# VectorE's sorts without waits for its own last instruction, in a vision block with sorted-feature experts

### Which function is being tuned?

```python
pe = softmax(posembed @ pos_w + pos_b)
y = _moe_mlp(hidden_states, sg_w, su_w, sd_w)
for i in range(16):
    gate_feature = hidden_states * pe[i] @ gate_w + gate_b
    gate_weight, gate_idx = jax.lax.top_k(gate_feature, 96)     # of 192, in sorted order
    gate_weight = jax.nn.softmax(gate_weight, axis=-1)
    gathered = jnp.take_along_axis(hidden_states, gate_idx, axis=-1)
    y = y + _moe_mlp(gathered * gate_weight, eg_w[i], eu_w[i], ed_w[i])
yn = layernorm(y) * ln_g + ln_b
return silu(yn @ m1_w + m1_b) @ m2_w + m2_b
```

### Which lines change?

The counter that orders VectorE's own sort instructions becomes two, one for even and one for odd pairs; each is cleared in the second round of a sort that uses the other. The last round's two FIND_INDEX8 increment `s_so` themselves, so a sort now counts 2. The semaphore `s_gu` goes, with VectorE's wait and increment for it after the first round; at the start ScalarE's third `gate` moves behind the first `exps`.

```diff
-        dch = sem("vector_chain")
+        dchs = [sem("vector_chain0"), sem("vector_chain1")]
-        s_gu = sem("gate_features_used")
             def gate(P, par):
                 act.wait_ge(s_g, P + 1)
-                act.wait_ge(s_gu, P + 1)
             def exps(P, par):
-                act.wait_ge(s_so, P + 1)
+                act.wait_ge(s_so, P * 2 + 2)
...
             gate(1, 1)
-            gate(2, 0)
             act.sem_clear(ach)
             exps(0, 0)
+            gate(2, 0)
...
             def indices(P, par):
-                start(s_so, P + 1)
+                start(s_so, P * 2 + 2)
...
             def link(ins):
                 made[0] += 1
-                ins.then_inc(dch, 1)
-                dve.wait_ge(dch, made[0])
+                ins.then_inc(dchs[chain[0]], 1)
+                dve.wait_ge(dchs[chain[0]], made[0])
             def new_chain():
                 made[0] = 0
-                dve.sem_clear(dch)
+                dve.sem_clear(dchs[chain[0]])
             def sort(P, par, slots):
-                new_chain()
+                chain[0] = par
+                made[0] = 0
                 base = 0
+                dch = dchs[par]
...
+                    last = r == ROUNDS - 1
...
                     for e in range(2):
                         dve.wait_ge(dch, base + 1 + e)
-                        ve.max_index(idx[:, par, e, 8 * r:8 * r + 8], v[e], src[e]).then_inc(dch, 1)
-                    if r < ROUNDS - 1:
+                        ins = ve.max_index(idx[:, par, e, 8 * r:8 * r + 8], v[e], src[e])
+                        ins.then_inc(s_so if last else dch, 1)
+                    if not last:
                         for e in range(2):
-                            ins = ve.match_replace(left[:, e, :], v[e], src[e], LOW).then_inc(dch, 1)
-                        base += 6
-                        if r == 0:
-                            dve.wait_ge(dch, base)
-                            dve.sem_inc(s_gu, 1)
-                    else:
-                        base += 4
-                        dve.wait_ge(dch, base)
-                        dve.sem_inc(s_so, 1)
+                            ve.match_replace(left[:, e, :], v[e], src[e], LOW).then_inc(dch, 1)
+                    base += 2 if last else 6
                     made[0] = base
                     replaced = base
+                    if r == 1:
+                        dve.sem_clear(dchs[1 - par])
...
             chain[0] = 0
             new_chain()
-            dve.sem_inc(s_gu, 2)
             tile_stats(0)
             normalise(0)
+            dve.sem_clear(dchs[0])
             sort(0, 0, {})
```

More of the change, by code:

```diff
@@ L1168, in _ @@
             made = [0]
+            chain = [0]
             def link(ins):
                 made[0] += 1
-                ins.then_inc(dch, 1)
-                dve.wait_ge(dch, made[0])
+                ins.then_inc(dchs[chain[0]], 1)
+                dve.wait_ge(dchs[chain[0]], made[0])
             def new_chain():
                 made[0] = 0
-                dve.sem_clear(dch)
+                dve.sem_clear(dchs[chain[0]])
             def start(s, value):
@@ L1353, in y_normalise @@
                                  ALU.subtract, ALU.mult).then_inc(s_yz, 1)
+            chain[0] = 0
             new_chain()
-            dve.sem_inc(s_gu, 2)
             tile_stats(0)
             normalise(0)
+            dve.sem_clear(dchs[0])
             sort(0, 0, {})
```

### Where does the old version spend its time?

How to read it: one execution, slowest core, us unless ns; L and a number is a source line. 1 busy time by engine, 2 the same in 40 slices (tenths; PEclk the granted TensorE clock), 3 DMA queues, 4 the chain that set the end, 5 groups by cost and what they waited for, 6 DMA issues and landing times. The chain is left out here.

```text
span 21132.7 us, 550866 instructions
## 1 busy us (share of the span) xinstructions
PE 17552.8 (83%) x137040; PEld 9696.9 (46%) x137040; DVE 18357.3 (87%) x95073; ACT 14547.3 (69%) x36439; POOL 9613.0 (45%) x18053
## 2 busy tenths in 40 slices
PE   7888888888888888888888888888888888888888
PEld 5666654444444444444444444444444444444444
DVE  3333359999999999999999999999999999999998
ACT  2222237777777777777777777777777777777777
POOL 0000015555555555555555555555555555555555
PEclk7666668888888888888888888888888888888888
DMA  1000000000000000000000000000000000000000
GB/s 32 17 16 17 16 12 5 5 5 5 5 5 5 5 5 5 5 5 5 5 5 5 5 5 5 5 5 5 5 5 5 5 5 5 5 5 5 5 5 4
DMA packets 520528, 146.68 MB, mean 7 GB/s; under 512 B 439995, under 2 KB 507926, under 8 KB 516694
## 3 DMA queue, kind: packets, MB, share of 16 engines
q1 hardware_dynamic: 516886, 106.31, 2.6%
HBM read 76.98 MB, written 29.20 MB: 5 GB/s over the span
## 5 line engine op out<-in xcount | busy, mean ns | idle before, releaser
L883 ACT ACTIVATE space<-bank,hrow 128x384 f32<-128x384 f32 x12672 | 7102.5, 581 | 411.0 <-PE bank L592 326.2
L1314 DVE FIND_INDEX8 idx<-vals,left 128x8 uint16<-128x192 f32 x17424 | 5918.0, 352 | 0.0
L592 PE MATMUL bank<-ab,spread 128*128 128x192 f16 x25344 | 4700.1, 277 | 1161.7 <-ACT space L883 1093.0
L1311 DVE MAX8 vals<-left 128x8 f32<-128x192 f32 x17424 | 5325.7, 347 | 120.8 <-DVE left L1317 118.4
L1317 DVE MATCH_REPLACE8 left<-vals,left 128x192 f32<-128x192 f32 x15840 | 5309.3, 343 | 0.0
L592 PEld LDWEIGHTS bank<-ab,spread 128*128 128x128 f16 x25344 | 2016.5, 104 | 4730.9 <-ACT space L883 2351.2
L1062 POOL TENSOR_TENSOR space<-space,mask 128x384 f32<-128x384 f32 x3168 | 2884.0, 910 | 2693.4 <-ACT space L889 2693.4
L603 PE MATMUL zbank<-space,xbd 128*32 128x192 f32 x50688 | 3877.7, 383 | 0.7 <-ACT space L883 0.3
L879 ACT ACTIVATE mask<-bank,hrow 128x384 bf16<-128x384 f32 x3168 | 1844.8, 582 | 2088.4 <-PE bank L587 2014.6
L587 PE MATMUL bank<-low,spread_l 128*128 128x192 f16 x12672 | 1885.9, 281 | 1545.4 <-ACT low L870 1210.9
L587 PEld LDWEIGHTS bank<-low,spread_l 128*128 128x128 f16 x12672 | 1140.6, 108 | 2430.9 <-ACT space L883 1756.8
(11 more groups left out here) (158 smaller groups left out, 25752.2 us busy)
## 6 DMA issues: line engine op xcount, KB each, us to landing
space<-in_x SPq DMA_DIRECT2D x64, 594.0 KB, 4.6
xbd<-xn_scratch SPq DMA_DIRECT2D x1584, 6.0 KB, 1.7
h_scratch<-hout SPq DMA_DIRECT2D x64, 148.5 KB
ht<-h_scratch SPq DMA_DIRECT2D x99, 96.0 KB, 1.9
xn_scratch<-xn SPq DMA_DIRECT2D x99, 96.0 KB, 1.7
hres<-h_scratch SPq DMA_DIRECT2D x99, 96.0 KB, 1.9
out<-ot SPq DMA_DIRECT2D x99, 96.0 KB, 1.7
edn<-in_ed_w SPq DMA_DIRECT2D x2, 1152.0 KB
```

What stands on the lines that cost most here:

```text
L592: ins = mm(banks[1 + n % 2][:, i * D:(i + 1) * D], spread[:, g % HALFG, :], ab[:, par, g // HALFG, :, :].rearrange("p e k -> p (e k)"), st ...
L883: af(onehot[:, j, :], src, ACT.Relu, bias=hrow[:, 0:1]).then_inc(s_oh, 1)
L1311: ve.max(v[e], src[e]).then_inc(dch, 1)
L1314: ve.max_index(idx[:, par, e, 8 * r:8 * r + 8], v[e], src[e]).then_inc(dch, 1)
```

### What were the times without the change?

| | |
|---|---|
| median of 3 runs | 21151.03 us |
| the profiled execution, its own time | 21134.59 us |
| its span | 21132.7 us |
| TensorE matmul busy | 17552.8 us, 83% |
| VectorE busy | 18357.3 us, 87% |
| ScalarE busy | 14547.3 us, 69% |
| GpSimd busy | 9613.0 us, 45% |
| FIND_INDEX8 on `left`, L1314 | 5918.0 us, x17424, 352 ns each |
| MAX8 on `left`, L1311 | 5325.7 us, x17424, 347 ns each |
| MATCH_REPLACE8 on `left`, L1317 | 5309.3 us, x15840, 343 ns each |
| TensorE clock granted, mean | 0.828 of full speed |

### Did it help?

New time over old: 0.9652, so faster.

The kernel after takes 20406.78 us (median of four runs, 20403.63 to 20423.96) against 21145.78 us for the kernel before, run beside it: a ratio of 0.9652 with a 95% interval of 0.9639 to 0.9664, or 739 us less. The forecast was 20670 us with a range from 20540 to 20880. Of the executions used further on one was slow (21058.85 us at a mean granted clock of 0.673): the profiled one of the run in which the wait is put late, so its trace is not used.

The account below looks back on a forecast made before the run. VectorE was taken to set the pace, with ScalarE's slack limiting the gain to 626 us. Of 729 us in drains, 610 us were expected saved and four fifths kept, some 480 us, giving 20670 us, range 20540 to 20880.

Parts of the forecast that it names:

- VectorE's idle time is its own, 0.92 us per sort: VectorE's sort start and first round: removing both drains saves (0.59 + 0.09) + (0.15 + 0.09) = 0.92 us, 729 us over 792 sorts.
- The 3.51 us once per tile, at the loop's turn, stay: VectorE's gap of 3.51 us once per tile looks like the loop's turn and was expected to remain.
- Some 0.15 us of the sort's start stays: Waits on other engines and one increment keep 0.15 us of the 0.59 us gap: 0.77 us per sort saved, 610 us.
- ScalarE's slack of 0.79 us per pair bounds the gain at 626 us: ScalarE's waits for sorts, 69.3 us over 87.7 pairs from 10000 to 12000 us, limit the saving to 626 us.
- four fifths of 610 us are kept: Slack is uneven, so ScalarE and TensorE set the pace in heavier pairs: some 480 us saved of 610 us.
- Slower by a fall of TensorE's clock, about 21450 us: TensorE's denser work is granted 0.81 instead of 0.86, adding 1.6% to the token stage; chance of slower 0.03.

### Why was the prediction too cautious: the bound from ScalarE's waits was not a bound?

**The main cause.** VectorE sets the pace of the whole token stage, and each of its 792 sorts lost, on average, 0.92 us in which it waited for its own last instruction and then for its sequencer, which carries out an engine's waits, increments and register arithmetic. 792 x 0.92 = 729 us, and the profiled span fell by 728.1 us (the median by 739 us). Taking away the drain after the first round alone, the wait for the instruction just issued, gave 167 us; putting it back alone into the new kernel cost 193 us; putting the wait at the sort's end back alone cost 401 us. Three more MAX8 in each sort, with no drain, cost 588 us: what VectorE's sort grows by, the kernel grows by.

**VectorE's idle time is its own, 0.92 us per sort: right.** The prediction took the gaps of 0.59 us between sorts and 0.15 us after the first round and added the lost overlap of 0.09 us at each place, as a later round shows it. That is what the change gave per sort on average.

**The 3.51 us once per tile, at the loop's turn, stay: wrong, by 0.90 us a turn.** The mean gap at a turn fell from 3.64 to 2.74 us over 97 turns, 87 us in all. The prediction's sum counted the same saving for all 792 sorts, the 97 at a turn among them, which doesn't go with its own sentence that this gap stays; so the sum came out right there against its reasoning. The trace shows why the gap fell: the sort's last wait stood ahead of the loop's branch, which started 0.21 us after the last FIND_INDEX8 had ended; in the new kernel it starts 0.53 us before that.

**Some 0.15 us of the sort's start stays: wrong, worth 119 us of the forecast.** The prediction expected that the waits on other engines and one increment would still show. At 598 of the 695 starts away from a turn nothing of it stays, and the next MAX8 starts some 0.08 us before the last FIND_INDEX8 has ended. The sequencer does this work while the sort still runs (its steps stand in the trace, though the timelines leave them out): for the sort that starts at 10067.00 us its register arithmetic begins at 10066.47 and its last step, the increment, at 10066.72 us, and the last FIND_INDEX8 ends only at 10067.07 us. In the kernel before, the same steps began 0.22 us after FIND_INDEX8 had ended, behind the signal and the clear. At the other 97 starts, one in each tile, a gap of 0.11 to 0.14 us stays. It is the sequencer's own, since the copied features and the exps and indices of two pairs earlier, all that this sort waits for, were ready over 15 us before; why it is late at this one place is open. With the wait for the last FIND_INDEX8 put back ahead of the sequencer's work the kernel lost 401 us, and with the same wait behind it only 151 us. The Trainium skill, page "Perfetto Trace Analysis", in its section "DVE / Act Engine Instruction (TENSOR_ADD, Activation, etc)", says that once an instruction is pushed into the wait queue the sequencer can fetch and decode the next. This trace agrees: the sequencer is at the next sort's register arithmetic 0.26 us before the last FIND_INDEX8 has started.

**ScalarE's slack of 0.79 us per pair bounds the gain at 626 us, and four fifths of 610 us are kept: wrong, the step that failed.** ScalarE's first instruction on a sort's result writes `nmax`, and its waits there were 69.3 us in the 2000 us from 10000 to 12000 us of the kernel before. Spread over the pairs of experts in this window that is 0.79 us for each, and the prediction took it, 626 us over 792 pairs, as the most that the other engines could give; of the 610 us that it expected VectorE to save (792 times 0.77 us) it kept four fifths, since the waits are uneven. The change gave 0.92 us per pair, more than all of it, and 28.8 us of waits were still there. The discount of a fifth took 130 us off the forecast, a little more than the 0.15 us above, and the fast end of the range, 20540 us, lies where a saving of 610 us puts it; the kernel was 133 us faster. Either size corrected alone would have given some 20570 or 20540 us, so both were needed for the miss, and it is the bound that kept the range from reaching further. Two readings were wrong in it.

The first is that the slack was taken as fixed. With VectorE's sorts cut by 20 of 22 replaces, so that the others set the pace, the kernel took 20036.78 us: the others can go 1.40 us per pair faster than the kernel before, not 0.79. ScalarE's waits count only where it stands at `nmax`. What the others need for a pair without that wait changed from kernel to kernel. These are the waits of `nmax` in the kernel before, after, with three more MAX8 per sort, and in the kernel before with only the first round's drain taken away, from 3500 to 20300 us (count of the instruction; then idle us and times), in this order:

```profile
L852 ACT ACTIVATE nmax<-vals x736: 197/204/207, 3518.9 to 20287.6; 128x2 f32<-128x2 f32 x184
...
  DVEq L1325: 565.3, 513
```

```profile
L850 ACT ACTIVATE nmax<-vals x768: 197/200/208, 3500.5 to 20289.6; 128x2 f32<-128x2 f32 x192
...
  DVE idx L1316: 163.3, 196
```

```profile
L851 ACT ACTIVATE nmax<-vals x742: 197/204/209, 3519.9 to 20290.3; 128x2 f32<-128x2 f32 x186
...
  DVE idx L1317: 582.9, 561
```

```profile
L850 ACT ACTIVATE nmax<-vals x742: 197/204/207, 3519.1 to 20280.1; 128x2 f32<-128x2 f32 x186
...
  DVEq L1320: 454.7, 501
```

A pair without the wait is (16800 - 565.3) / 736 = 22.06 us before, (16800 - 163.3) / 768 = 21.66 us after, (16800 - 582.9) / 742 = 21.86 us with the longer sorts, and (16800 - 454.7) / 742 = 22.03 us with the first drain alone gone; one pair more or less in the count moves each by 0.03 us. What the others do for a pair became 0.40 us shorter with the change. TensorE's clock moved the same way. These are the busy times and the clock before and after over the same stretch:

```profile
3500.00:20300.00 16800.00, 13892.47 (x113975) 7176.09 (x113974) 15968.99 (x85981) 12847.90 (x32038) 8881.96 (x16660) 0.86 0.03 5
```

```profile
3500.00:20300.00 16800.00, 14087.44 (x118760) 7346.05 (x118762) 16514.76 (x89597) 13360.74 (x33388) 9283.55 (x17362) 0.88 0.03 5
```

TensorE is busy 13892.47 / 736 = 18.88 us per pair before and 14087.44 / 768 = 18.34 us after. How much of the 0.40 us is the clock wasn't isolated. Making the new kernel's sorts longer brought back 0.20 us of it, by VectorE's pace alone. The other 0.17 to 0.20 us goes with the sort's end: the kernel with the first drain alone gone ran at the same pace as the one with longer sorts, 742 pairs in this stretch, kept the old end, and needs 0.17 us more. The earlier signal (0.04 instead of 0.09 us to ScalarE) may be a part of that; it wasn't tried by itself.

The second is the discount of a fifth for uneven pairs. It assumed that the heavier pairs would bind. They didn't: VectorE can be ahead by one sort, and in the new kernel its listed gaps from 10000 to 12000 us are 12 loop's turns and no other.

**Slower by a fall of TensorE's clock, about 21450 us: the opposite happened.** This was the prediction's rival, that denser work would be granted less clock, 0.81 instead of 0.86. With less waiting per pair the mean clock went up, 0.86 to 0.89 from 10000 to 12000 us, and back to 0.86 when three MAX8 made the sorts longer again. The same pair of a tile shows the two levels, behind the light stretch at its start. First the kernel before, then after (busy us of TensorE comes first, the granted clock third from the end):

```profile
10045.00:10050.00 5.00, 3.15 (x20) 1.51 (x19) 4.26 (x23) 4.13 (x13) 3.58 (x8) 1.00 0.00 0
10050.00:10055.00 5.00, 3.89 (x22) 2.18 (x23) 5.00 (x29) 3.41 (x8) 0.96 (x2) 0.68 0.01 2
```

```profile
10115.00:10120.00 5.00, 3.15 (x30) 1.56 (x25) 5.00 (x28) 4.57 (x11) 2.34 (x4) 1.00 0.00 0
10120.00:10125.00 5.00, 4.49 (x50) 2.13 (x49) 5.00 (x30) 4.47 (x11) 2.30 (x6) 1.00 0.02 5
```

Before, the clock is at 2.4 GHz (1.00) through the light 5 us, and part of the next 5 us is granted at 1.2 GHz, a mean of 0.68; after, it stays at 2.4 GHz. TensorE was busy for 3.15 of the light 5 us in both. This is one pair of one tile and shows what happens, not why in each case; the kernel after also falls to 1.2 GHz elsewhere, for one at a clock of 0.50 from 10160 to 10165 us. The Trainium skill, page "TensorE: Matmul & The Clock Gate", in its section "What's actually happening", has the clock gated by how busy the array has been recently; by that rule, less waiting gives more clock, and the direction of the mean clock seen here agrees.

### What carries over to other kernels?

Where one engine has no wait on others, as VectorE here, a gap between its own instructions is time of the kernel; take the best-packed place of the same program as the measure, and price a gap as its length plus the overlap that is lost there. The wait of the others for that engine is not an upper bound of what they can give: it is read at one instruction and in the slow kernel, and here it read 0.79 us per pair where 1.40 us could be given. A stand-alone wait for an engine's own last instruction exposes the register and semaphore work that follows it, so let the instruction itself carry the signal, alternate counters so that a clear needs no drain, and where a drain must stay, put it last before the next instruction (151 us here instead of 401 us).

### What did the runs show of the hardware?

- The same wait of VectorE for its own last instruction cost 0.506 us per sort ahead of three waits on other engines with their register work, and 0.19 us behind them.
- Waits that hang on MAX8 and FIND_INDEX8 for an instruction two places earlier show no gap: successive rounds overlap by 0.08 us, with MAX8's waits and, in the kernel that leaves the later replaces and these waits out, without them.
- The mean granted clock of TensorE went with the pace of an engine that feeds it, over the longest stretch read of each kernel: 0.86 at 22.83 us per pair (16800 / 736), 0.86 and 0.85 in two kernels at 22.64 (16800 / 742), 0.88 at 21.88 (16800 / 768) and 0.90 at 21.42 (16000 / 747) in the kernel with the shortest sorts.
- The gap of VectorE at the loop's turn was 3.64 us before and 2.74 us after, means of 97 turns, with the branch itself unchanged: it now starts while the sort's last instruction still runs.
- VectorE's sequencer was late at one place of the program in every tile, the same one each time and another one in another kernel: a gap of 0.11 to 0.14 us instead of an overlap of 0.08 us in the new kernel, and of 0.95 instead of 0.59 us in the kernel before with the first drain gone.
